# A four-layer conditioned sequence kernel: work moved between VectorE, ScalarE and GpSimd

## The diff under test

The repeated last 16 columns of the normalised input are no longer computed twice by VectorE but copied by one operation, and TensorE's two wide transposes are ordered before the two that read the copies. The second bf16 parts are cast by ScalarE, and GpSimd's third parts move to a later place in its order. GpSimd computes the sign of a Householder step. GpSimd also updates the rows, as a multiplication and an addition, and VectorE waits for that before it broadcasts the next row; two shuffles no longer wait for one another. New semaphores: `xh_copied`, `vb_done`; `norm_done` is gone.

```diff
+        step = sb("step", [DR, C])
...
                 used(eng, ("qk", u, j))
 
+        def shuffles(j):
+
+            return sum(2 - k // 32 for k in range(j + 1))
+
         def norm_job(n):
...
                     norm, sa, g, sg, dot, w = (qsc[:, k:k + 1] for k in range(1, 7))
                     alpha, head = vb[:, j:j + 1], heads[:, j:j + 1]
-                    pool.wait_ge(sig_done, j + 1)
+                    pool.wait_ge(vb_done, shuffles(j))
                     if j >= 1:
                         pool.wait_ge(qr_done, j)
+                    link(nc.gpsimd.tensor_scalar(sg, alpha, 0.0, 0.5, ALU.is_ge, ALU.subtract))
+                    pool.wait_ge(sig_done, j + 1)
                     link(nc.gpsimd.tensor_tensor(norm, qsc[:, 0:1], phalf[0:DR, :], ALU.pow))
-                    pool.wait_ge(dot_done, 2 * j + 2)
-
                     link(nc.gpsimd.tensor_tensor(sa, sg, norm, ALU.mult))
+                    pool.wait_ge(dot_done, j + 1)
                     link(nc.gpsimd.tensor_tensor(head, alpha, sa, ALU.add))
...
                     link(nc.gpsimd.tensor_tensor(g, g, mone[:, :], ALU.pow))
                     link(nc.gpsimd.tensor_scalar(w, Pt[:, j:j + 1], sa, dot, ALU.mult, ALU.add))
-                    nc.gpsimd.tensor_scalar(w, w, g, below[:, j:j + 1], ALU.mult, ALU.mult).then_inc(norm_done, 1)
+                    link(nc.gpsimd.tensor_scalar(w, w, g, below[:, j:j + 1], ALU.mult, ALU.mult))
+                    link(nc.gpsimd.tensor_scalar(step[:, j + 1:C], vb[:, j + 1:C], w, None, ALU.mult))
+                    nc.gpsimd.tensor_tensor(Pt[:, j + 1:C], Pt[:, j + 1:C], step[:, j + 1:C],
+                                            ALU.add).then_inc(qr_done, 1)
                 elif name == ("vqt",):
...
             third_parts(1)
             deviation(2)
-            third_parts(2)
             for u in range(NU + 1):
...
                         for name in rotation_jobs(u, g)[0]:
                             rotation(name)
-                    if g == SPREAD_AT and 2 * B <= u + 2 < NU:
+                    if g == 0 and u + 2 < 2 * B or g == SPREAD_AT + 1 and 2 * B <= u + 2 < NU:
                         third_parts(u + 2)
...
                     if u + 3 < NU and g == norm_at(u)[0]:
                         deviation(LN_ORDER.index((1, u + 3)))
-                if u + 3 < 2 * B:
-                    third_parts(u + 3)
 
...
                                                D(name)[:, :].rearrange("p (n k) -> p n k", n=NT)), name)
 
+            def second_casts(u):
+
+                c = CH[u // B]
+                for j, (lo, hi) in enumerate(QKJ[u // B]):
+                    remainder(act, u, j)
+                    nc.scalar.copy(parts[0:c, 1, lo:hi, :], r1[0:c, lo:hi, :]).then_inc(p2_done, 1)
+
             def maxima(u):
...
                 qk_of(u)
                 v_of(u)
+                second_casts(u)
             used(act, ("rep", NL - 1))
...
                     if g == 0 and u + 2 < NU:
                         v_of(u + 2)
+                    if g == 0 and u + 2 < 2 * B:
+                        second_casts(u + 2)
                     for i in range(3):
...
                     if g == SPREAD_AT and 2 * B <= u + 2 < NU:
                         first_parts(u + 2)
+                    if g == SPREAD_AT + 1 and 2 * B <= u + 2 < NU:
+                        second_casts(u + 2)
                     if g == 1 and u >= 1:
...
                 for k in range(NT):
                     nc.vector.tensor_scalar(xh[:, k, 0:C], x[:, b, k, :], mv[:, k, 0:1], rstd[:, k:k + 1],
-                                            ALU.subtract, ALU.mult)
-                    nc.vector.tensor_scalar(xh[:, k, C:P + SR].rearrange("p (s r) -> p s r", r=CR),
-                                            x[:, b, k, P:C].unsqueeze(1).to_broadcast([P, SLOTS - 1, CR]),
-                                            mv[:, k, 0:1], rstd[:, k:k + 1],
                                             ALU.subtract, ALU.mult).then_inc(xh_ready, 1)
+                dve.wait_ge(xh_ready, NT * (n + 1))
+                nc.vector.tensor_copy(xh[:, :, C:P + SR].rearrange("p n (s r) -> p n s r", r=CR),
+                                      xh[:, :, P:C].unsqueeze(2).to_broadcast([P, NT, SLOTS - 1, CR])
+                                      ).then_inc(xh_copied, 1)
 
...
                         nc.vector.tensor_tensor(r1[0:c, lo:hi, :], qn[0:c, lo:hi, :], parts[0:c, 0, lo:hi, :],
                                                 ALU.subtract).then_inc(r1_done, 1)
-                    remainder(dve, u, j)
-                    if u >= 1:
-                        dve.wait_ge(parts_out[(u - 1) % 2], 16 * 3 * ((u - 1) // 2 + 1))
-                    nc.vector.tensor_copy(parts[0:c, 1, lo:hi, :], r1[0:c, lo:hi, :]).then_inc(p2_done, 1)
 
...
                     ins = nc.vector.tensor_copy(Pt[:, :], D(name)[0:DR, 0:C])
                 release(ins, name)
-
-            def update_rows(j):
-
-                w = qsc[:, 6:7]
-                dve.wait_ge(norm_done, j + 1)
-                nc.vector.scalar_tensor_tensor(Pt[:, j + 1:C], vb[:, j + 1:C], w, Pt[:, j + 1:C], ALU.mult,
-                                               ALU.add).then_inc(qr_done, 1)
-                dve.wait_ge(qr_done, j + 1)
 
...
                 d = D(name)
                 if kind == "vqt":
-                    update_rows(DR - 1)
                     reflectors()
...
                         used(dve, ("pt",))
                     else:
-                        update_rows(j - 1)
+                        dve.wait_ge(qr_done, j)
                     rows = 32 * (j // 32)
                     for to in range(rows, DR, 32):
-                        link(nc.vector.stream_shuffle(vb[to:to + 32, :], Pt[rows:rows + 32, :], [j % 32] * 32))
+                        nc.vector.stream_shuffle(vb[to:to + 32, :], Pt[rows:rows + 32, :],
+                                                 [j % 32] * 32).then_inc(vb_done, 1)
+                    dve.wait_ge(vb_done, shuffles(j))
                     nc.vector.tensor_tensor_reduce(out=junk[:, j:C], in0=vb[:, j:C], in1=vb[:, j:C], scale=4.0,
                                                    scalar=0.0, op0=ALU.mult, op1=ALU.add,
                                                    accum_out=qsc[:, 0:1]).then_inc(sig_done, 1)
-                    nc.vector.tensor_scalar(qsc[:, 4:5], vb[:, j:j + 1], 0.0, 0.5, ALU.is_ge,
-                                            ALU.subtract).then_inc(dot_done, 1)
                     nc.vector.tensor_tensor_reduce(out=junk2[:, j:C], in0=Pt[:, j:C], in1=vb[:, j:C], scale=1.0,
...
                 for k in range(NT):
                     nc.tensor.transpose(d[:, k * P:(k + 1) * P], src[:, k, 0:P], ident[:, :])
+                if src is xh:
+                    pe.wait_ge(xh_copied, value // NT)
+                for k in range(NT):
                     last = nc.tensor.transpose(d[0:more, T + k * P:T + (k + 1) * P], src[:, k, P:P + more],
```

More of the change, by code:

```diff
@@ L374, in cond_sequence_kernel @@
         qrs_done = sem("qrs_done")
-        norm_done = sem("norm_done")
         vn_done = sem("vn_done")
@@ L394, in cond_sequence_kernel @@
         xh_ready = sem("xh_ready")
+        xh_copied = sem("xh_copied")
+        vb_done = sem("vb_done")
         p1_done = sem("p1_done")
```

## The computation

```python
# layers 0, 1, 2 (feed-forward of layer 1: four experts, top 2)
h = layernorm(x) * (1 + scale) + shift
q, k, v = split(h @ W_qkv + b_qkv)          # 16 heads of 9; layer 2 normalises q and k
x = x + gate * (softmax(q @ k.T * 9**-0.5) @ v @ W_proj + b_proj)
h = layernorm(x) * (1 + scale2) + shift2
x = x + gate2 * (gelu(h @ W1 + b1) @ W2 + b2)
# layer 3
U, _ = qr(P)                                 # P is 144 x 64
R = expm(A)                                  # A: skew, 64 x 64, from silu(cond) @ W.T + b
z = x @ U
x = x + (z @ R - z) @ U.T
```

## Baseline

| what | before |
|---|---|
| median of 3 runs | 737.17 us |
| profiled execution, its own time | 740.56 us |
| its span | 738.8 us |
| mean granted TensorE clock | 0.724 |
| busy: PE, DVE | 523.8 us (71%), 470.6 us (64%) |
| busy: ACT, POOL | 309.4 us (42%), 240.3 us (33%) |
| chain that ended last | PE 49%, DVE 29%, issue 9%, POOL 6%, ACT 4% |

### One profiled run, no edit

One profiled execution on the slowest core, in us unless ns is written; L12 is line 12 of the kernel. 1 busy time (PEld: TensorE's weight loads), 2 busy tenths in 40 slices (PEclk: granted clock), 3 DMA queues, 4 the chain that ended last, 5 costly groups with the idle time before them and its releaser, 6 DMA issues.

```text
span 738.8 us, 11111 instructions
## 1 busy us (share of the span) xinstructions
PE 523.8 (71%) x3506; PEld 318.0 (43%) x3506; DVE 470.6 (64%) x1533; ACT 309.4 (42%) x430; POOL 240.3 (33%) x574
## 2 busy tenths in 40 slices
PE   2594768754725837468967967976997768979766
PEld 2360321432412414235734744653674445656534
DVE  7525595768868777675576676666757575463421
ACT  0202322442632624435826835855572642524201
POOL 6100133445454454553342531542334240000000
PEclk9855575775866757767966985996796785876856
DMA  7334120620200102002000200110020020000000
GB/s 202 96 99 135 42 60 14 197 58 15 73 13 25 49 2 58 16 16 60 1 0 1 73 1 0 42 33 2 14 60 2 0 73 1 1 3 1 1 24 8
DMA packets 47451, 29.04 MB, mean 39 GB/s; under 512 B 6004, under 2 KB 45462, under 8 KB 47268
## 3 DMA queue, kind: packets, MB, share of 16 engines
q1 hardware_dynamic: 47394, 28.34, 13.3%
HBM read 22.28 MB, written 5.94 MB: 38 GB/s over the span
## 4 chain that ended last, share of the span: by engine, by line
PE 49%; DVE 29%; issue 9%; POOL 6%; ACT 4%; SPq 1%; DMA 1%; DVEq 0%; POOLq 0%; ACTq 0%
PE A L1798 9%; PE D L1818 6%; PE O L1645 4%; PE D L1558 3%; DVE nm L1100 3%; PE D L1606 3%; PE D L1732 3%; DVE sc L1110 2%; PE A L1803 2%; PE D L1829 2%; DVE vb L1308 2%; DVE cut L983 2%; PE A L1631 2%; PE D L1538 2%; DVE stats L1015 1%
## 5 line engine op out<-in xcount | busy, mean ns | idle before, releaser
L898 ACT ACTIVATE PT<-A 128x1024 f32<-128x1024 f32 x96 | 98.3, 1024 | 89.4 <-PE A L1631 89.1
L712 POOL TENSOR_TENSOR qsc<-qsc,phalf 64x1 f32<-64x1 f32 x64 | 36.6, 572 | 205.5 <-DVE qsc L1309 205.5
L1798 PE MATMUL A<-h2T,W 128*128 128x256 f32 (+1 forms) x240 | 94.1, 487 | 1.6 <-ACT h2F L870 1.2
L836 ACT CAST sc<-D 128x512 bf16<-128x512 f32 x96 | 55.8, 585 | 93.0 <-PE D L1606 92.8
L1606 PE MATMUL D<-KS,QS 54*128 54x256 bf16 x384 | 45.3, 318 | 63.9 <-DVE nm L1100 56.2
L1100 DVE TENSOR_REDUCE nm<-D 128x2 bf16<-128x512 f32 x96 | 66.3, 691 | 24.0 <-PE D L1606 23.0
L1645 PE MATMUL O<-PT,V 128*32 128x256 f32 x768 | 66.4, 468 | 6.9 <-DVE ob L1137 5.8
L1818 PE MATMUL D<-W,G 128*128 128x144 f32 (+1 forms) x480 | 66.0, 288 | 3.8 <-DVE Z L1212 1.9
L1818 PEld LDWEIGHTS D<-W,G 128*128 128x128 f32 (+1 forms) x480 | 60.9, 190 | 10.1 <-issue 4.1
L684 POOL TENSOR_TENSOR rstd<-ve,mhalf 128x2 f32<-128x2 f32 x24 | 18.4, 765 | 139.5 <-DVE ve L1022 139.5
L1798 PEld LDWEIGHTS A<-h2T,W 128*128 128x128 f32 (+1 forms) x240 | 43.7, 229 | 25.6 <-issue 21.1
(11 more groups left out here) (264 smaller groups left out, 1049.5 us busy)
## 6 DMA issues: line engine op xcount, KB each, us to landing
parts_scratch<-parts SPq DMA_DIRECT2D x36, 144.0 KB
QS<-parts_scratch SPq DMA_DIRECT2D x144, 36.0 KB
KS<-parts_scratch SPq DMA_DIRECT2D x144, 36.0 KB
W<-in_L_cond_w_dram SPq DMA_DIRECT2D x10, 288.0 KB
gates<-gates_scratch SPq DMA_DIRECT2D x3, 576.0 KB, 5.4
W<-in_L_cond_W_dram SPq DMA_DIRECT2D x1, 1134.0 KB
WF<-in_L_cond_w_dram SPq DMA_DIRECT2D x5, 216.0 KB
x<-in_x_dram SPq DMA_DIRECT2D x4, 144.0 KB, 2.6
```

Source lines behind the costliest of these rows:

```text
L712: link(nc.gpsimd.tensor_tensor(norm, qsc[:, 0:1], phalf[0:DR, :], ALU.pow))
L836: release(nc.scalar.copy(sc[:, h // 2, :, :], D(name)[:, :].rearrange("p (n k) -> p n k", n=NT)), name)
L898: release(nc.scalar.activation(PT[:, n % NPT, :, :], A(name)[:, :, :], ACT.Exp, scale=SCALE), name)
L1798: mm(o, W1[L][:, e, c * P:c * P + rows], h2T[:, :], start=True, stop=False)
```

## Expected

VectorE was taken to bound the first five units, TensorE's feed-forward mostly from the fifth on. Net 2.1 us per early unit, 10 us over five, plus perhaps 2 us later, gave 725 us, range 712 to 738.

## Timing with the edit

New time over old: 1.0186, so slower.

The changed kernel takes 750.92 us (median of 4 runs, 750.28 to 752.17) against 737.11 us for the kernel before (median of 4 runs): a ratio of 1.0186, 95% interval 1.0144 to 1.0228. It is slower by 13.8 us. The profiled execution took 750.6 us, its span is 748.9 us.

The account below looks back on a forecast made before the run.

Parts of the forecast that it names:

- That VectorE sets the pace of the early units: First five of twelve units: the chain runs through VectorE's maxima, bf16 cuts and Householder steps, crossing to GpSimd and back.
- That most steps would hide GpSimd's extra work: Householder steps: most hide GpSimd's extra; in perhaps three steps of an early unit the loop binds, growing about 0.55 us.
- The step ahead of the residual: End of the steps: the residual behind a step starts about 1.0 us later, counted as 0.5 us loss per early unit.
- The size of the added work: GpSimd's Householder step: two added operations on about 115 columns, 0.5 us each, 1.0 us per step.
- The growth of a tight step: VectorE-GpSimd loop in Householder steps: where it binds, it grows by about 0.55 us a step.
- The sum per early unit: Each of the first five units: gain 4.3 us, loss 2.2 us, net 2.1 us.
- The 0.33 us a step: VectorE's Householder step: the update leaves it, 0.33 us of the about 0.45 us a step lost there.
- The rest of the change: Per early unit: second casts about 1.5 us, normalisation some 0.25 us twice, wide transposes about 0.5 us earlier; sign leaves VectorE.
- The way to the other side: Householder steps: GpSimd becomes the loop in most, 64 x 0.55 us, a third on the chain: 745 us; slower: chance 0.15.

## Looking back

### Why the prediction was wrong

The main cause: moving the row update of a Householder step to GpSimd made the loop between VectorE and GpSimd longer, and in the early units that loop is what the time goes by. Moved alone it made the kernel slower by 19.8 us (738.32 to 758.08 us); with the rest of the change kept and the update put back on VectorE the kernel was 8.7 us faster than before (729.59 us). A round below is the time from one step's power on GpSimd to the next step's, and a tight step is one at which VectorE is idle until GpSimd is done.

- **That VectorE sets the pace of the early units** was half right. The chain of waits in units 1 to 4, summed by engine, had VectorE for 49% and GpSimd for 16% before, and 20% and 61% after: it ran through both in turn, row, sums, scalars, update, next row. In a tight step it doesn't help that the work changes engine; only the sum counts. GpSimd's part grew by 1.24 us and VectorE's shrank by 0.32 us, so a tight step went from 4.46 to 5.38 us.

- **That most steps would hide GpSimd's extra work**, with perhaps three of an early unit's seven bound at a price of 0.55 us each, is the step that failed. It rested on two rows of waits: GpSimd waited 205.5 us for VectorE, 3.2 us a step, and VectorE for GpSimd only 6 times. The first isn't all slack: VectorE's next sums come from the updated rows, and the update needs GpSimd's result, so a part of that wait is VectorE's share of the loop itself, 1.48 us in the tight step. The second counts only steps at which VectorE was seen idle for a while. Two rows of the kernel before show a step that it leaves out:

```profile
320.81 0.44 POOL L720 TENSOR_SCALAR qsc<-qsc,below 64x1 f32<-64x1 f32 x1
...
321.68 0.32 DVE L1172 SCALAR_TENSOR_TENSOR Pt<-vb,qsc,Pt 64x112 f32<-64x112 f32 x1
```

GpSimd ends at 321.25 and VectorE's update starts at 321.68 with no wait listed: 0.43 us of slack, less than the 0.92 us by which the loop grows. Counted in the timeline, 12 of the 64 updates before began within 0.15 us of GpSimd's end and 26 within 0.6 us. In units 1 to 4, with seven steps each, 16 of the 28, four a unit, had less than 0.6 us. After the change VectorE starts within 0.15 us of GpSimd's end in 19 of the 28; one starts 0.81 us behind, and two a unit 4.2 to 5.2 us. With the update alone moved, the seven rounds of unit 4 changed by -0.21, +1.20, +0.09, +0.87, +0.86, +0.86 and +0.42 us, 4.1 us together; the last, with 0.43 us of slack, grew by about that much less than the two tight ones ahead of it.

- **The step ahead of the residual**, one a unit, has 4.4 us between GpSimd's end and VectorE's next row after the change, and is bound all the same: behind it GpSimd adds the residual, VectorE waits for that to take the moments, and GpSimd makes the layer norm's power. That wait of VectorE for the residual grew from 10.0 to 15.8 us in total. The prediction had this delay, at about 1.0 us a unit, half of it lost; with the update alone moved this round of unit 4 grew by 0.87 us (the fourth of the seven above).

- **The size of the added work** was close: 1.0 us estimated, 1.24 us measured (0.60 and 0.42 us for 114 columns and the links). **The growth of a tight step** was put at 0.55 us and is 0.92 us, since GpSimd's part grew by 0.24 us more and VectorE's shrank by 0.32 us and not by 0.45 us. A part of that is the sign: on GpSimd it ends 0.09 us behind VectorE's first sum and holds up the power, where before the power followed the sum.

- **The sum per early unit** had a gain of 4.3 us and a loss of 2.2 us. Measured over units 1 to 4, the rest of the change without the update gains 4.5 us, 1.1 us a unit, and the update alone loses 13.4 us, 3.4 us a unit; both together lose 8.0 us, 2.0 us a unit where 2.1 us were to be won. So the rest of the change was put too high too: the 4.3 us hold about 3.0 us for it (4.3 less four times 0.33). The 0.33 us a step that the update was to free on VectorE bought nothing that shows, and VectorE waits longer: 39.6 us at 27 steps instead of 10.7 us at 6.

- **The rest of the change** (copied columns and reordered transposes, casts on ScalarE, sign on GpSimd, shuffles that don't wait for one another) was judged rightly in direction: 8.7 us faster together. How much each gives isn't separated. With the casts back on VectorE and the third parts in their old place the changed kernel took 753.47 us, 1.0234 times the kernel before against 1.0186, and the intervals overlap. The sign on GpSimd stays in the 729.59 us as well, so it can't be the main cause; alone it wasn't tried.

- **The way to the other side** was named: GpSimd as the loop in most steps, at 745 us. Its sum, a third of 64 x 0.55 us beyond the gains, doesn't give that time: it is 11.7 us, which makes 748.9 us on top of 737.2. That side came about, though GpSimd was the loop in most steps of units 1 to 4 only, and at 750.92 us. A chance of 0.15 was too little for a loop whose tight steps the timeline showed.

That it is the length of the step, and not the new place of the work or its signals, is shown by cutting the two new operations to one column each, with every operation and semaphore kept: 0.54 us less a step gave 728.83 us, 0.9881 times the kernel before, with VectorE busy as long as in the changed kernel (429.6 and 430.1 us).

### What to carry to other kernels

When two engines hand one value back and forth, as here, look at the length of the whole round and not at the free time of the engine that takes the work: in a round without slack the move gains only if the work gets shorter by it, and in one with slack it costs what goes beyond the slack. Before such a move, go through the timeline and write down for each round how long after the giver's end the taker starts: a round with less slack than the added time is bound, even where no wait is listed. Work that isn't part of a round (here the repeated columns and the casts) looks like the better thing to take off a busy engine: without the row update the change gained 8.7 us, though the parts weren't tried one by one.

### What the runs showed of the hardware

Of GpSimd's time for rows of this width a little under half is fixed: on 64 partitions the addition took 0.183 us for one column and 0.416 us at the median of 80 to 143 columns, about 2.1 ns a column for some 111 columns, and the multiplication 0.283 and 0.588 us, about 2.8 ns a column; VectorE had done both in one operation of 0.33 us for 114 columns. The Trainium skill (GPSIMD Engine Reference, section 3.1) puts a two-input elementwise operation at about 2.6 cycles of 1.2 GHz per element, an estimate of 2.2 ns; the addition agrees with it at 2.1 ns.

The third parts, in their new place, ran into the normalisation. The normalising operation took at most 355 ns before (first fence) and up to 1180 ns after, and with the third part beside it two of them took 1.81 us (second and third fence):

```profile
L1030 DVE TENSOR_SCALAR xh<-x,mv,rstd x48: 343/347/355, 13.9 to 717.4; 128x144 f32<-128x144 f32 x48
```

```profile
L1049 DVE TENSOR_SCALAR xh<-x,mv,rstd x48: 346/353/1180, 14.0 to 727.6; 128x144 f32<-128x144 f32 x48
```

```profile
188.46 1.77 POOL L699 TENSOR_TENSOR parts<-r,parts 96x512 bf16<-96x512 f32 x2
188.52 1.81 DVE L1049 TENSOR_SCALAR xh<-x,mv,rstd 128x144 f32<-128x144 f32 x2 [0.81 <-POOL rstd L690]
```

Ten of the 48 were lengthened so, in five pairs; the median is 353 ns. With the casts and third parts back in their old place the mean was 351 ns again, and the 96x256 casts, which run beside the third parts there as in the kernel before, took 1087 ns (1017 ns before). On ScalarE they took 412 ns. So the collision was moved rather than made: it cost a cast before and costs the normalisation after, and without the row update the changed kernel is faster than the one before in spite of it (729.59 against 738.32 us). The Trainium skill (SBUF — State Buffer, "Who interferes with whom") says that of a GpSimd instruction and a VectorE one in a two-port mode the later one waits for the whole of the other; the start of the two normalisations 0.06 us behind GpSimd's two operations, and their end 0.10 us behind them, agree. That the normalisation ran in such a mode no trace shows.
